# x, weights and tables laid out by the host; no transposes in the first stage; first weights in two pieces

## The diff under test

The host hands in x by features (xt), the three weights of each set side by side in SBUF's layout (wsets), and the tables already turned; the output is stored by tokens and the host turns it back. The transposes of x and of the tables, and VectorE's copies of them, are gone. The first weights come in four pieces, of which the first column block of gate and the whole of up come first; the first group of x goes through ScalarE's queue. The products that keep TensorE busy ahead of the first tile multiply zeros from `act` instead of transposing `ident`: 7 of them in place of 7 and 6. GpSimd's copies of fc2 wait for the load of the tables instead of for their transposes.

```diff
-WARM_UP = (7, 6)
-X_TILE = [3 * g for g in range(NG - 1)]
-X_HI_TILE = [0] + [t + 1 for t in X_TILE[1:]]
-L1W_TILE = [19 + 2 * i for i in range(6)]
+WARM_UP = 7
+FIRST = ((0, P), (F, 2 * F), (P, F), (2 * F, 3 * F))
+X_HI_TILE = [3 * g for g in range(NG - 1)]
...
         def _(sp):
-            def load_raw(par, gate, up, down, free):
+            def load_set(par, n, free):
                 if free is not None:
                     sp.wait_ge(wlo_done, free)
-                for q, w in ((0, gate), (1, up)):
-                    sp.dma_start(raw[:, par, q * F:(q + 1) * F], w).then_inc(raw_in[par], 16)
-                sp.dma_start(raw[:, par, 2 * F:3 * F].rearrange("p (c d) -> p c d", c=FC),
-                             down.rearrange("(c p) d -> p c d", p=P)).then_inc(raw_in[par], 16)
+                w = wsets[n] if isinstance(n, int) else wsets[bass.ds(n, 1)].rearrange("a p f -> (a p) f")
+                sp.dma_start(raw[:, par, :], w).then_inc(raw_in[par], 16)
             def load_x(g):
-                sp.dma_start(xtok[:, g * GB:(g + 1) * GB, :],
-                             x[g * GB:(g + 1) * GB].rearrange("b n d -> n b d")).then_inc(x_in[g], 16)
-            for i in range(2):
-                sp.dma_start(xtok[:, 2 * i:2 * i + 2, :], x[2 * i:2 * i + 2].rearrange("b n d -> n b d")) \
-                    .then_inc(x0_in[i], 16)
-            sp.dma_start(raw[:, 0, 0:F], Sg).then_inc(first_in[0], 16)
-            sp.dma_start(raw[:, 0, F:2 * F], Su).then_inc(first_in[1], 16)
+                sp.dma_start(xT[:, g * GT:(g + 1) * GT], xt[:, g * GT:(g + 1) * GT]).then_inc(x_in[g], 16)
+            for i, (a, b) in enumerate(FIRST):
+                sp.dma_start(raw[:, 0, a:b], wsets[0][:, a:b]).then_inc(first_in[i], 16)
             load_x(1)
...
         def _(pool):
-            pool.wait_ge(tr_done, 5)
+            pool.wait_ge(l1w_in, 48)
             for s in range(1, 2 * GB):
                 pool.tensor_copy(w2[:, s // GB, s % GB, :, 0:SHARED], w2[:, 0, 0, :, 0:SHARED]).then_inc(fc2_ok, 1)
...
         def _(sc):
-            sc.wait_ge(ident_ok, 2)
-            sc.activation(act[0:1, 0, 0:1], ident[0:1, 0:1], ACT.Silu)
-            for i in range(2):
-                x0_hi(i)
-            for q in (1, 2):
-                first_hi(q)
+            sc.dma_start(xT[:, 0:GT], xt[:, 0:GT]).then_inc(x_in[0], 16)
+            sc.wait_ge(zero_ok, 1)
+            sc.activation(act[0:1, 1, 0:1], act[0:1, 0, 0:1], ACT.Silu)
+            x_hi(0)
+            for i in (1, 2, 3):
+                set0_hi(i)
             round_(0, 0)
...
         def _(ve):
-            for i in range(2):
-                x0_out(i)
+            ve.memset(act[:, 0, 0:P], 0.0).then_inc(zero_ok, 1)
             ve.wait_ge(first_in[0], 16)
-            ve.tensor_copy(rbuf[:, SET_AT[0]:SET_AT[0] + F], raw[:, 0, 0:F]).then_inc(sg_hi, 1)
-            first_lo(0)
-            for i in range(2):
-                x0_lo(i)
-            first_lo(1)
+            ve.tensor_copy(rbuf[:, SET_AT[0]:SET_AT[0] + P], raw[:, 0, 0:P]).then_inc(first0_hi, 1)
+            ve.wait_ge(first0_hi, 1)
+            split_lo(rbuf[:, SET_AT[0] + WSET:SET_AT[0] + WSET + P], raw[:, 0, 0:P], rbuf[:, SET_AT[0]:SET_AT[0] + P],
+                     first_lo)
+            x_lo(0)
+            set0_lo(1, F, F + P, first_lo)
+            set0_lo(2, P, F, wlo_done)
+            set0_lo(1, F + P, 2 * F, wlo_done)
             round_(0, 0)
...
         def _(pe):
-            pe.wait_ge(ident_ok, 2)
-            def x_turn(g):
-                pe.wait_ge(x_in[g], 16)
-                reach(pe, xt_done, g)
-                for j in range(GB):
-                    mm = pe.transpose(psX[g % 2][:, j * P:(j + 1) * P], xtok[:, g * GB + j, :], ident[:, :])
-                mm.then_inc(xt_ready, 1)
...
             def keep_busy(n):
                 for _ in range(n):
-                    pe.transpose(psG[1][:, 0:P], ident[:, :], ident[:, :])
-            keep_busy(WARM_UP[0])
-            for i in range(2):
-                pe.wait_ge(x0_in[i], 16)
-                for j in range(2):
-                    mm = pe.transpose((psX[0], psY[0])[i][:, j * P:(j + 1) * P], xtok[:, 2 * i + j, :], ident[:, :])
-                mm.then_inc(xt_ready, 1)
-            keep_busy(WARM_UP[1])
+                    pe.matmul(psG[1][:, 0:P], act[:, 0, 0:P], act[:, 0, 0:P], start=True, stop=True)
+            pe.wait_ge(zero_ok, 1)
+            keep_busy(WARM_UP)
             for t in range(TILES):
                 if t % FC == 0 and t > 0:
-                    pe.wait_ge(xlo_done, t // FC + 2)
+                    pe.wait_ge(xlo_done, t // FC + 1)
+                if t == 1:
+                    pe.wait_ge(wlo_done, 2)
                 if t == FC:
                     pe.wait_ge(wlo_done, 3)
                 slot(0, t, head=True)
-                if t in X_TILE:
-                    x_turn(X_TILE.index(t) + 1)
...
-                if t in L1W_TILE:
-                    l1_weights(L1W_TILE.index(t))
...
-    result = nc.dram_tensor("out_x", (B, P, P), mb.dt.float32, kind="ExternalOutput").ap()
+    result = nc.dram_tensor("out_x", (P, B, P), mb.dt.float32, kind="ExternalOutput").ap()
```

More of the change, by code:

```diff
@@ L62, in reach, with build_kernel @@
     eng.wait_ge(sem, value)
-def build_kernel(nc, x, fside, sgate, idx1, idx2, idx3, Wg, Wu, Wd, Sg, Su, Sd,
-                 fc1_w, fc1_b, fc2_w, fc2_b, ex_w, ex_b, W2, b2,
-                 Wi0, Wi1, Wo, sWi0, sWi1, sWo, g0, g1, out):
+def build_kernel(nc, xt, fside, sgate, idx, wsets, fc1_t, fc1_b, fc2_t, ex_t, tab1, W2, b2,
+                 Wi0, Wi1, wo_t, g0, g1, out):
     with ExitStack() as ctx:
@@ L134, in build_kernel @@
         h1f = h1[:, :, :, :].rearrange("p a c n -> p (a c n)")
-        xtok = h1f.rearrange("p (b d) -> p b d", b=B)
         hT = h1f[:, 0:2 * F].rearrange("p (a n) -> p a n", a=2)
@@ L143, in build_kernel @@
         ssb = w2f[:, 2 * GT:6 * GT].rearrange("p (a j n) -> p a j n", a=2 * 2, j=GB)
-        exraw = woe[:, :, :, :].rearrange("p e c n -> p (e c n)")[:, 0:4 * F].rearrange("p (r f) -> p r f", r=4)
-        fc2raw = wcat[0:SHARED, 0, :, :].rearrange("p j n -> p (j n)")
-        fc1raw = wcat[:, 1, :, :]
         def wset(par, lo, q, c):
@@ L160, in ring @@
             return rbuf[:, at:at + GT]
-        x0_in = [sem("x0_in0"), sem("x0_in1")]
         x_in = [sem(f"x_in{g}") for g in range(NG)]
         small_in, idx_in, l1w_in, g_in = sem("small_in"), sem("idx_in"), sem("l1w_in"), sem("g_in")
-        first_in = [sem("first_in0"), sem("first_in1"), sem("first_in2")]
+        first_in = [sem(f"first_in{i}") for i in range(len(FIRST))]
         raw_in = [sem("raw_in0"), sem("raw_in1")]
@@ L171, in build_kernel @@
         ident_ok, hot_ok = sem("ident_ok"), sem("hot_ok")
[L172 to L175, removed]
+        xhi_done, xlo_done = sem("xhi_done"), sem("xlo_done")
+        zero_ok = sem("zero_ok")
+        first0_hi, first_hi, first_lo = sem("first0_hi"), sem("first_hi"), sem("first_lo")
+        gates_ok, g1b_ok = sem("gates_ok"), sem("g1b_ok")
+        fc1hi_ok, fc1lo_ok, fc2_ok = sem("fc1hi_ok"), sem("fc1lo_ok"), sem("fc2_ok")
         bias_ready, bias_ok = sem("bias_ready"), sem("bias_ok")
@@ L228, in _ @@
                 load_x(g)
[L229 to L235, removed]
@@ L236, in _ @@
-            sp.dma_start(table1[:, SHARED:P], ex_b).then_inc(g_in, 16)
-            sp.dma_start(table1[:, 0:SHARED], fc2_b.partition_broadcast(E1)).then_inc(g_in, 16)
+            load_set(1, 1, None)
+            sp.dma_start(fc1T[:, :], fc1_t).then_inc(l1w_in, 16)
+            sp.dma_start(w2[:, 0, 0, :, 0:SHARED], fc2_t).then_inc(l1w_in, 16)
+            sp.dma_start(exT[:, :, :, :], ex_t).then_inc(l1w_in, 16)
+            sp.dma_start(idxb[:, :, :], idx[0:2, :].partition_broadcast(E2)).then_inc(g_in, 16)
@@ L238, in _ @@
+            sp.dma_start(table1[:, :], tab1).then_inc(g_in, 16)
             sp.dma_start(table2[:, :], b2).then_inc(g_in, 16)
             with nc.allow_non_contiguous_dma(reason="128 x 4 and 128 x 2 numbers"):
-                sp.dma_start(fc1b[:, :], fc1_b.rearrange("(c p) -> p c", p=P)).then_inc(g_in, 16)
+                sp.dma_start(fc1b[:, :], fc1_b).then_inc(g_in, 16)
                 sp.dma_start(g1s[:, :], g1).then_inc(g_in, 16)
-            sp.dma_start(g0s[:, :, :], g0.rearrange("(a p) d -> p a d", p=P)).then_inc(g_in, 16)
@@ L243, in _ @@
-            sp.dma_start(idxs[0:1, 0, :], idx1.rearrange("(a b) -> a b", a=1)).then_inc(idx_in, 16)
-            sp.dma_start(idxs[0:1, 1, :], idx2.rearrange("(a b) -> a b", a=1)).then_inc(idx_in, 16)
-            sp.dma_start(idxs[0:1, 2, :], idx3.rearrange("(a b) -> a b", a=1)).then_inc(idx_in, 16)
+            sp.dma_start(g0s[:, :, :], g0).then_inc(g_in, 16)
+            sp.dma_start(idxs[0:1, :, :], idx.rearrange("(o a) b -> o a b", o=1)).then_inc(idx_in, 16)
             with sp.Fori(1, NPAIR) as p:
[L248 to L253, removed]
@@ L254, in _ @@
```

(175 more changed lines are left out.)

2 lines of the change are left out of this document (removed).

## The program it belongs to

```python
x = x + L0(x)   # 8 gated experts and a shared one, weighed by two tables of gates
x = x + L1(x)   # gelu layer, fc2 (96 columns) beside a chosen expert (32 columns)
x = x + L2(x)   # a chosen 128x128 product per batch
x = x + L3(x)   # chosen and shared gated layers, mixed by a softmax gate

def L0(h):      # D=128, F=512; h is 32 batches x 128 tokens x 128 features, fp32
    g = einsum('bsd,edf->ebsf', h, Wg)
    u = einsum('bsd,edf->ebsf', h, Wu)
    experts = einsum('ebsf,efd->ebsd', silu(g) * u, Wd)
    y = einsum('be,ebsd->bsd', gating_probs, experts)
    shared = (silu(h @ Sg) * (h @ Su)) @ Sd
    return (1 - sg) * y + sg * shared
```

## Baseline

| what | value |
|---|---|
| time, median of 3 runs | 836.01 us (835.7 to 836.42) |
| profiled execution, its span | 834.8 us |
| TensorE (PE) busy, share of the span | 825.1 us, 99% |
| VectorE (DVE), ScalarE (ACT), GpSimd (POOL) busy | 71%, 56%, 2% |
| chain that ended last | PE 98%, DVE 1% |
| mean granted TensorE clock | 0.997 |
| 16 to 30 us: PE, DVE, ACT busy | 14.00, 12.55, 9.08 us |
| 30 to 50 us: PE, DVE, ACT busy | 20.00, 18.33, 12.34 us |
| starts of two products with nothing between, at 17.47 and 17.70 us | 0.23 us apart |

### One profiled run, no edit

The page is one execution under the profiler, slowest core; times in us unless marked ns, Lnnn a source line. Parts: engine busy times, 40 slices in busy tenths (PEclk is TensorE's granted clock), DMA queues, the critical chain, the costliest instruction groups (busy, mean ns, idle before and its releaser), DMA issues.

```text
span 834.8 us, 14327 instructions
## 1 busy us (share of the span) xinstructions
PE 825.1 (99%) x4031; PEld 693.0 (83%) x4032; DVE 595.7 (71%) x1227; ACT 464.0 (56%) x834; POOL 18.2 (2%) x49
## 2 busy tenths in 40 slices
PE   9999999999999999999999999999999999999996
PEld 7888888888888888888888888888889988888885
DVE  6888777777787778778777777787745544555555
ACT  5555555555555555555556555555665455444544
POOL 0003000000000000000000000010011000000000
PEclk9999999999999999999999999999999999999998
DMA  9101001001001001000100400000112100000001
GB/s 267 37 1 39 1 0 38 2 1 38 2 0 38 1 0 29 11 1 0 38 0 0 128 0 0 1 0 0 51 40 73 41 1 1 2 26 0 25 2 51
DMA packets 28167, 20.62 MB, mean 25 GB/s; under 512 B 2703, under 2 KB 23655, under 8 KB 28103
## 3 DMA queue, kind: packets, MB, share of 16 engines
q1 hardware_dynamic: 28102, 19.95, 8.3%
HBM read 17.84 MB, written 2.10 MB: 24 GB/s over the span
## 4 chain that ended last, share of the span: by engine, by line
PE 98%; DVE 1%; DMA 0%; issue 0%; ACT 0%; SPq 0%; DVEq 0%
PE psG L911 11%; PE psG L913 10%; PE psG L912 10%; PE psU L913 10%; PE psU L911 10%; PE psU L912 10%; PE psY L913 9%; PE psY L912 9%; PE psY L911 9%; PE psY L1115 3%; PE psY L1021 3%; PE psX L1105 2%; PE psX L1030 1%; PE psX L922 0%; DMA raw<-in_L_cond_Sg 0%; PE psX L1153 0%
## 5 line engine op out<-in xcount | busy, mean ns | idle before, releaser
L380 ACT ACTIVATE act<-psG 128x512 f32<-128x512 f32 x288 | 172.2, 598 | 246.9 <-PE psG L913 246.7
L610 DVE TENSOR_TENSOR hid<-act,psU 128x512 f32<-128x512 f32 x288 | 197.8, 687 | 123.5 <-ACT act L380 114.1
L549 DVE TENSOR_TENSOR rbuf<-hid,rbuf 128x512 fp32r<-128x512 f32 x288 | 196.6, 683 | 0.0
L386 ACT ACTIVATE rbuf<-hid 128x512 fp32r<-128x512 f32 x288 | 179.8, 624 | 2.6 <-DVE hid L610 1.5
L911 PE MATMUL psG<-xhi,rbuf 128*128 128x512 f32 x287 | 113.2, 394 | 0.0
L913 PE MATMUL psY<-rbuf 128*128 128x512 f32 x288 | 112.1, 389 | 0.0
L911 PE MATMUL psY<-rbuf 128*128 128x512 f32 x288 | 112.1, 389 | 0.0
L912 PE MATMUL psY<-rbuf 128*128 128x512 f32 x288 | 112.0, 389 | 0.0
L912 PE MATMUL psG<-xhi,rbuf 128*128 128x512 f32 x287 | 111.9, 390 | 0.0
L913 PE MATMUL psG<-xlo,rbuf 128*128 128x512 f32 x287 | 111.8, 390 | 0.0
L913 PE MATMUL psU<-xlo,rbuf 128*128 128x512 f32 x287 | 111.7, 389 | 0.0
(11 more groups left out here) (176 smaller groups left out, 1001.8 us busy)
## 6 DMA issues: line engine op xcount, KB each, us to landing
raw<-in_L_cond_Wi SPq DMA_DIRECT2D x10, 256.0 KB, 2.8
raw<-in_L_cond_Wg SPq DMA_DIRECT2D x8, 256.0 KB, 2.7
raw<-in_L_cond_Wu SPq DMA_DIRECT2D x8, 256.0 KB, 3.0
raw<-in_L_cond_Wd SPq DMA_DIRECT2D x8, 256.0 KB, 3.5
wcat<-in_L_cond_W SPq DMA_DIRECT2D x32, 64.0 KB, 1.8
h<-in_x SPq DMA_DIRECT2D x7, 256.0 KB, 5.2
out_x<-h SPq DMA_DIRECT2D x6, 256.0 KB, 2.3
woe<-in_L_cond_Wo SPq DMA_DIRECT2D x5, 256.0 KB, 4.8
```

Source lines behind the costliest of these rows:

```text
L380: sc.activation(act[:, c % 2, :], psG[c % 2][:, :], ACT.Silu).then_inc(silu_done, 1)
L386: sc.activation(ring((s - 1) // FC % 2, k, 0), hid[:, k, :], ACT.Copy).then_inc(hi_done, 1)
L549: ve.tensor_tensor(dst, value, hi.bitcast(F32), ALU.subtract).then_inc(done, 1)
L610: ve.tensor_tensor(hid[:, c, :], act[:, c % 2, :], psU[c % 2][:, :], ALU.mult).then_inc(mul_done, 1)
```

## Expected

The prediction took the whole kernel to be bound by TensorE. It summed 5.2 us from TensorE's stream and 1.8 us from the head to 7.0 us, so 836.0 becomes 829.0 us, range 826.6 to 831.2.

## Measured

Change in run time: -0.89%.

| | before | after |
|---|---|---|
| time, median | 835.89 us (835.70 to 836.42) | 828.49 us (827.87 to 829.43) |
| span of the profiled execution | 834.8 us | 827.3 us |
| first product of the first tile | 5.53 us | 5.14 us |
| second tile, first product | 9.50 us | 7.84 us |
| third tile, first product | 11.52 us | 9.78 us |

Second tile, third tile and second round mean their first product. The change takes 7.4 us off: ratio 0.9911, 95% interval 0.9899 to 0.9923. The table places it: the 7.47 us are complete when the second round starts, and nothing after that moves. Of them 1.74 us come ahead of the third tile (11.52 against 9.78) and 5.73 us between there and the second round (66.36 us against 60.63).

What follows compares the result with a forecast made beforehand.

Steps and rivals of the forecast that it cites:

- TensorE's stream is the limit: Whole kernel: TensorE bounds it, with 98% of the span in the chain of waits and no idle time from 10 us.
- Faster loads and larger packets behind the head: Behind the head: these and fewer VectorE copies count only if TensorE would wait for them.
- The 0.1 us put down for the store's larger rows: End of the kernel: the store's larger rows may give 0.1 us.
- A group of transposes costs 0.43 us: Behind the first tile: four transposes and a product take 0.66 us against 0.23; 12 groups give 5.2 us.
- VectorE, 90% busy in the first round: First round: VectorE loses 13 copies of up to 0.68 us, so its load falls with TensorE's.
- GpSimd's copies in VectorE's dense stretch: First round: GpSimd's copies now fall into its dense stretch, a small risk; no size given.
- The first product comes near 4.2 us and the second tile near 7.0: Head: first product from 5.53 to near 4.2 us, second tile from 9.50 to near 7.0 us.
- The second tile comes 2.5 us earlier: Head: 2.5 us gained, less up to 1 us if the clock does not rise earlier; 1.8 us counted.
- The way to a slower time: Warm-up ends before data lands, half rate lasts until about 30 us: loses 10 us, about 839 us; chance of slower 0.03.
- A 64 KB piece of gate at the head of its queue: Head: a 64 KB piece leads the queue, x comes on another one; first product estimated near 4.2 us.

## Looking back

### Why the prediction was right

The kernel went from 835.89 to 828.49 us, where 829.0 was forecast. The main cause is that TensorE, which is busy for 99% of the span, lost instructions that stood in its own stream. Twelve groups of four transposes, put back alone into the changed kernel, took it from 828.49 to 834.02 us: 5.5 of the 7.4 us. The rest is the earlier start: the third tile begins 1.74 us earlier. It was not taken apart by a run; by the two timelines 0.70 us of it is a thirteenth group of transposes, which stood between the first and the second tile.

The steps of the forecast:

- TensorE's stream is the limit, with no idle time from 10 us on, so each product or transpose removed from it is time won. Right, apart from two waits of 0.2 us and the last 7 us of the span, behind its last product. From the first product of the third tile to that of the second round the change saves 5.73 us (66.36 to 60.63), the transposes put back alone cost 5.82 us there, and from the start of the second round to the end all of this is the same: 756.9 us with the change, without it and with the transposes back.
- Faster loads and larger packets behind the head count only if TensorE would wait for them. Right: the DMA packets fell from 28167 to 13073, and those 756.9 us stayed. The 0.1 us put down for the store's larger rows can't be seen in them either.
- A group of transposes costs 0.43 us, 5.2 us in all. A little low: it costs 0.48 us, 5.7 in all. The forecast counted the group and the first product behind it. The next products run a few hundredths of a microsecond slower as well, so that the tile behind the group takes 2.17 us instead of 2.04. Whole tiles, with and without a group, would have given 0.36 + 0.13 us.
- VectorE, 90% busy in the first round, does not matter. Right, nearly: its 13 copies put back alone (8.9 us of work) cost 0.63 us between the third tile and the second round, and the kernel took 828.95 us. The risk named beside it, GpSimd's copies in VectorE's dense stretch, did not come: they ran from 19.2 to 26.3 us, and TensorE waited for nothing there.
- The first product comes near 4.2 us and the second tile near 7.0. Too early: 5.14 and 7.84. The mis-sized term is the landing of the loads. The last to come was x: its high part was begun at 4.37 us, took ScalarE 0.63 us, and the first product followed at 5.14. The profile's table of loads (size, us from issue to landing) says it; the kernel before and then the kernel after:

```profile
h<-in_x SPq DMA_DIRECT2D x2, 128.0 KB, 2.2
```

```profile
xT<-in_xt ACTq DMA_DIRECT2D x1, 256.0 KB, 3.6
...
raw<-in_wsets SPq DMA_DIRECT2D x1, 64.0 KB, 3.3
```

  x took 3.6 us. The 64 KB piece at the front of its queue took 3.3 us, longer than 128 KB of x had taken before (2.2 us), while x and the further pieces were on their way too. Whether sharing the engines with them is the reason was not tried.
- The second tile comes 2.5 us earlier, and a clock that does not rise earlier takes back up to 1 us of that; 1.8 us were counted. The sum was right (1.74 us up to the third tile), by two misses that cancel: the second tile came 0.84 us later than forecast, and the spacing of products changed from 0.43 to 0.23 us near 9.0 us, not near 10.7 as before. Had it changed near 10.7 us again, 1.66 us more at the wide spacing would have cost about 0.8 us, an estimate from the two spacings. This is partly luck: in other executions with the same TensorE stream up to there it changed anywhere from 7.0 to 10.3 us.
- The way to a slower time, a clock that stays at half rate until about 30 us, did not come, and no run shows the 30 us. Even without the products of zeros ahead of the first tile, after 4.97 us without work, the spacing changed near 9.9 us, and that kernel took 829.66 us. What the warm-up is worth the runs can't resolve.
- A 64 KB piece of gate at the head of its queue: part of the head's gain, but small. With gate in one piece, and VectorE's program kept at its length, the second tile starts 0.34 us later; in another execution with one piece 0.94 us, with x landing later too.

### What to carry to other kernels

Where one engine is busy from end to end, cost a removed instruction by whole periods with and without it (here tiles of 2.40 and 2.17 us against 2.04), not by its own duration or by that of its neighbour alone. Load at the engine beside it can be left out of the sum as long as the trace shows the busy engine never waiting, even at 90%; here, with 13 copies put back, TensorE waited once, for 0.2 us, where VectorE was busy for 13.96 of 14.00 us. When an experiment changes the number of instructions ahead of a loop, look at the stretches around the loop's jumps before blaming the edit.

### What the runs showed of the hardware that was not expected

- At each jump back of the loop over rounds VectorE stands, and two instructions ahead of the loop decided for how long. With two VectorE instructions fewer there, VectorE stood for 4.2 to 4.6 us at each of three jumps instead of 2.0 to 2.4, TensorE waited up to 1.6 us each time, and the kernel took 835.0 us instead of 829.8. Two idle instructions put it right. The shorter stand is in every kernel here and is hidden: TensorE has no wait there. Around the first jump the traces list five loads of instructions with the longer stand and four with the shorter. That where the loop lies in VectorE's program decides how many loads it waits for fits this, but is not shown: the traces don't say whose instructions were loaded. The Trainium skill, page "Runtime: NRT & Kernel Launch", section "Instruction fetch mechanics", says that a taken branch whose target lies outside the pages at hand makes the engine wait for a load of instructions. The traces agree in that the time is issue time at the jump and loads of instructions stand beside it.
- The change of the products' spacing from 0.43 to 0.23 us (the lower and the upper of TensorE's two clock levels, 1.2 and 2.4 GHz) came near 9.0, 10.3 and 7.0 us in three kernels with the same TensorE stream up to it, and near 10.7 and 12.1 us in two executions of one kernel (gate in one piece). Between the two extremes of the three lie 1.5 us at the third tile (8.73 and 10.25), about the 1.6 us by which runs of the changed kernel differ (827.87 to 829.43); that the one makes the other is not shown. The Trainium skill, page "TensorE: Matmul & The Clock Gate", Part 1, says that this point varies from run to run by about half a microsecond either way. The traces agree that it varies, but by more: 3.3 us between the three kernels, 1.4 us between the two executions, whose first products lay 0.6 us apart (5.49 and 6.05). The granted clock in the profile reads 1.00 ahead of the change too: in the trace its first record begins only at the change (10.67 us before, 9.01 after, 10.30 and 6.98 in the two other kernels). So ahead of it the spacing has to be read instead.
